# Turned rows of a recommendation kernel laid out tile by tile, with the exp restoring the old order

**Profile.** One profiled execution on the slowest core, in us unless ns is written; L12 is line 12 of the kernel. 1 busy time (PEld: TensorE's weight loads), 2 busy tenths in 40 slices (PEclk: granted clock), 3 DMA queues, 4 the chain that ended last, 5 costly groups with the idle time before them and its releaser, 6 DMA issues.

```text
span 209.6 us, 5878 instructions; the slowest of 8 cores (196.1 to 209.6 us)
## 1 busy us (share of the span) xinstructions
PE 134.7 (64%) x2486; PEld 107.2 (51%) x2486; DVE 116.0 (55%) x324; ACT 114.9 (55%) x229; POOL 74.6 (36%) x72
## 2 busy tenths in 40 slices
PE   0001005690299968787978868779885988979820
PEld 0001004490298647566666656657655766877720
DVE  3099996570772453891582679148278825732300
ACT  2396952680086458529718843870963586485120
POOL 0069903375724543353442526333334400000000
PEclk9999999997559999999999999999999999999955
DMA  3710002566951101510240170143025000000000
GB/s 80 191 46 3 0 0 13 88 82 46 53 158 41 20 22 11 155 38 9 29 166 13 17 162 25 16 71 120 13 21 174 13 9 6 0 6 4 0 3 0
DMA packets 10100, 10.07 MB, mean 48 GB/s; under 512 B 6788, under 2 KB 7092, under 8 KB 10068
## 3 DMA queue, kind: packets, MB, share of 16 engines
q1 hardware_dynamic: 8116, 7.71, 15.1%
q0 software_dynamic: 1952, 1.94, 9.4%
HBM read 9.30 MB, written 0.05 MB: 45 GB/s over the span
## 4 chain that ended last, share of the span: by engine, by line
DVE 25%; PE 25%; ACT 21%; DMA 10%; issue 8%; SPq 3%; POOL 2%; another core or an unknown queue 2%; POOLq 0%; DVEq 0%; ACTq 0%
ACT seq_t L896 18%; PE hot_ps L1023 5%; PE pre L1078 4%; DMA rows<-emb_item,index 4%; PE pre L1069 4%; DVE one_hot L705 4%; DMA constants_in<-constants 4%; DVE rows L728 3%; DVE hidden L603 3%; PE pool_bank L1088 2%; PE turned L1049 2%; DVE mix L695 2%; DVE mix L700 2%; DVE hidden L613 2%; PE pool_bank L1094 2%
## 5 line engine op out<-in xcount | busy, mean ns | idle before, releaser
L463 POOL DMA_INDIRECT rows<-emb_item,index x58 | 60.4, 1041 | 80.3 <-PE pre L1049 25.0
L1023 PE MATMUL hot_ps<-cat_parts,one_hot 128*128 128x96 bf16 x720 | 38.4, 214 | 8.7 <-issue 6.3
L1023 PEld LDWEIGHTS hot_ps<-cat_parts,one_hot 128*128 128x128 bf16 x720 | 34.9, 103 | 13.3 <-issue 10.0
L896 ACT ACTIVATE seq_t<-turned 96x512 f32<-96x512 f32 x30 | 31.6, 1163 | 16.5 <-issue 12.2
L705 DVE TENSOR_SCALAR one_hot<-hot_ids,constants_in 128x512 bf16<-128x512 f16 (+8 forms) x91 | 39.0, 481 | 0.9 <-DMA hot_ids<-hot_cats 0.6
L909 ACT ACTIVATE hidden<-pre,bias_q 128x200 f32<-128x200 f32 x96 | 32.7, 431 | 11.9 <-PE pre L1069 10.6
L1069 PE MATMUL pre<-seq_t,mix 96*32 96x200 f32 x768 | 34.7, 334 | 5.5 <-ACT seq_t L896 5.5
L728 DVE TENSOR_REDUCE rows<-hot_ps 128x160 f32<-128x480 f32 x40 | 25.5, 649 | 16.9 <-PE hot_ps L1023 11.6
L1069 PEld LDWEIGHTS pre<-seq_t,mix 96*32 96x32 f32 x768 | 24.0, 109 | 14.5 <-ACT seq_t L896 6.6
L1049 PE MATMUL turned<-constants_in,rows 128*96 128x128 f32 x128 | 20.1, 297 | 6.9 <-ACT seq_t L896 3.6
L1049 PEld LDWEIGHTS turned<-constants_in,rows 128*96 128x96 f32 x128 | 14.7, 138 | 10.8 <-ACT seq_t L896 6.6
(11 more groups left out here) (145 smaller groups left out, 148.5 us busy)
## 6 DMA issues: line engine op xcount, KB each, us to landing
hot_ids<-hot_cats SPq DMA_DIRECT2D x7, 480.0 KB
hot_ids<-hot_cats SPq DMA_DIRECT2D x7, 320.0 KB, 4.5
rows<-emb_item,index POOLq DMA_INDIRECT x58
weights_in<-weights SPq DMA_DIRECT2D x1, 684.5 KB, 9.3
cat_f<-cat_table SPq DMA_DIRECT2D x1, 496.0 KB, 10.0
probs<-exps SPq DMA_DIRECT2D x28, 3.1 KB
ids_in<-ids SPq DMA_DIRECT2D x1, 200.0 KB, 2.6
constants_in<-constants SPq DMA_DIRECT2D x1, 179.5 KB, 8.0
```

The costliest lines, as they stand in the source:

```text
L463: pool.indirect_dma_start(dst, None, table, bass.IndirectOffsetOnAxis(ap=index.bitcast(U32), axis=0)).then_inc(done, 16 * tiles_done)
L896: nc.scalar.activation(dst, src, ACT.Copy).then_inc(turned_read, 1)
L1023: ins = mm(hot_ps[n % 2][:, i * D:(i + 1) * D], one_hot[half][:, block_at:block_at + P], cat_parts[:, BASES.index(base + j * P)].rearrange ...
```

**Old kernel.**

| | before |
|---|---|
| time, median of 3 runs | 213.87 us (210.72 to 214.74) |
| time of the profiled execution | 211.39 us |
| its span (slowest core) | 209.6 us |
| spans of the 8 cores | 196.1 to 209.6 us |
| TensorE matmul busy | 134.7 us (64%) |
| VectorE busy | 116.0 us (55%) |
| ScalarE busy | 114.9 us (55%) |
| chain that ended last: copies into `seq_t` (L896) | 18% of the span |

**Computes.**

```python
def _attention_pool(seq, tgt, w1, b1, w2, b2):     # seq: (B, 200, 96)
    t = jnp.broadcast_to(tgt[:, None, :], seq.shape)
    cat = jnp.concatenate([seq, t, seq - t, seq * t], axis=-1)
    h = jax.nn.relu(cat @ w1 + b1)
    logits = h @ w2 + b2
    w = jax.nn.softmax(logits, axis=1)
    return jnp.sum(w * seq, axis=1)
```

**Modification.** In `turned_block`, the 200 positions of a sequence in `seq_t` are stored in the order tile, rank (t r) where they were stored rank, tile (r t). Hidden values, scores and logits take over this order. The exp reads the logits as they are and writes its output in the order rank, tile, so everything after it is as it was. Nothing else is changed.

```diff
         def turned_block(u, k):
 
             n = min(TT, T - k * TT)
-            return (seq_t[u % SEQS][:].rearrange("d b (r t) -> d t b r", r=R)[:, k * TT:k * TT + n],
+            return (seq_t[u % SEQS][:].rearrange("d b (t r) -> d t b r", r=R)[:, k * TT:k * TT + n],
                     turn_ring[k % TURN_RING][:, 0:n * P].rearrange("d (t b r) -> d t b r", t=n, b=GB))
...
-                nc.scalar.activation(exps[s][:], logits[s][:], ACT.Exp, bias=neg_max[s][:, 0:1],
+                nc.scalar.activation(exps[s][:].rearrange("p (r t) -> p t r", r=R),
+                                     logits[s][:].rearrange("p (t r) -> p t r", r=R), ACT.Exp, bias=neg_max[s][:, 0:1],
                                      accum_out=total[s][:]).then_inc(exps_ready, 1)
```

**Effect.** Change in run time: -8.1%.

The changed kernel took 192.75 us, median of 10 runs (191.21 to 194.59). The kernel before, run 10 times beside it, took 214.01 us (208.49 to 215.57). The ratio is 0.919 (95% interval 0.909 to 0.929). That ratio leaves out the executions in which one half of the chip was disturbed, so it gives a smaller gain, 8%, than the two medians do. The profiled execution took 191.51 us with a span of 189.7 us, 19.9 us less than the span of before.

What follows compares the result with a forecast made beforehand. Bound: a chain of waits, 17.6 us a unit, 6.0 us of it ScalarE's pass. Saving 13.6 us less the exp's 1.5 us gave about 12 us, 213.9 to 202 us, range 196 to 208.

Steps and rivals of the forecast that it cites:

- A copy falls from 1163 to about 600 ns: ScalarE's 512-element copy into `seq_t`: with runs of eight neighbours about 0.6 us, like the `hot_ids` copy's 596 ns.
- ScalarE's pass over a unit's seven blocks falls from 6.0 to about 3.4 us: ScalarE's copies before the exp: 6.0 to about 3.4 us, with TensorE's 25 transposes (3.0 us) becoming the partner.
- 1.8 us a unit for seven units: Share of the pass's 2.6 us reaching the end in each of seven units; hot-id matmuls used to hide part.
- 1 us in the last unit: Gain in the last unit, where VectorE does three of the blocks: 1 us, within the 13.6 us total.
- The exp costs 0.2 us eight times, 1.5 us: ScalarE's exp writing at 100-byte stride: 200 elements at 0.9 ns more, 0.2 us, eight times, 1.5 us.
- The rival, float32 runs of eight written no faster, 215 us: Copies into `seq_t` gain nothing, only the exp's 1.5 us is added: 215 us; within 2% had chance 0.08.

Runs made afterwards that it cites:

- run 10: Not a label but a count, "run 10 times": the kernel before, unchanged, executed beside the changed kernel; 214.01 us.

**Why the prediction was right, and which term was too small.**

The prediction was 202 us from 213.9, a gain of 12 us, range 196 to 208. Measured were 192.75 us against 214.01, and a ratio of 0.919, a gain of about 17 us. On the 213.87 us from which the prediction set out the ratio gives 196.5 us, just inside the range; the median of 192.75 us lies below it. The direction held, and so did the cost of the stride; the gain per unit was mis-sized, because a second path from the slow copies to TensorE was left out.

**The main cause.** The copies from PSUM into `seq_t` wrote single float32 elements 100 bytes apart and took 1163 ns for 512 elements; with eight neighbours in a row they take 599 ns. The exp of the unit before stands behind the copies on ScalarE, so it comes sooner too. Together this removes 17.8 us of TensorE's waits for the copies and for `spread`, the pooling weights made from the exp (18.5 to 0.7 us), out of a span that fell by 19.9 us.

**A copy falls from 1163 to about 600 ns: right.** It was read off another copy of the same pattern with short runs, which took 596 ns, and came to 599 ns. With runs of only two neighbours it was 654 ns.

The Trainium skill, page "Vector Engine (DVE) Microarchitecture Reference", section 5.2 Measured stream behaviour on trn2, says that a port streams at its full rate only while elements come in runs of at least two adjacent 4-byte words that start on an 8-byte boundary, and that hops between such runs are free. The pairs here start at even positions. VectorE's copies agree (689 ns with pairs, 687 ns with runs of eight), and ScalarE's nearly do, with 0.1 ns an element left over for pairs. The page "SBUF — State Buffer" of the Trainium skill, section Door 1, speaks of 16-byte lines that want at least two hits each; the pairs agree with that too, and do not tell the two accounts apart.

**ScalarE's pass over a unit's seven blocks falls from 6.0 to about 3.4 us, and TensorE's transposes set its pace: right.** From the first copy to the exp it took 3.0 us (134.15 to 137.19 us).

**1.8 us a unit for seven units reach the end, because the category (`hot`) matmuls used to hide part of the pass: this step failed, the term was too small.** From the second to the last unit, a unit fell from 17.9 to 14.8 us, by 3.1 us. There are six such units and not seven: the first brought nothing, as the second began at 73.30 us before and 73.17 us after. The 1.8 us stand for the blocks being ready sooner, and that part was 2.07 us where one unit of each kernel was compared: `hide`, the matmuls that read the blocks, began 4.84 us after the unit's first transpose and not 6.91.

Left out was the second way in which the pass held TensorE back: the exp stands behind the copies on ScalarE, and from it hang the probabilities, their DMA, `spread` and the pooling matmuls. In the same comparison the pooling came another 1.63 us sooner, and of the two paths to it this was the one that ended last. A kernel with the fast copies but the exp held back by 2.7 us, to about where it used to begin, took 214.6 us, as slow as before. TensorE's clock was lower in it (0.83 to 0.91 in four units), which by an estimate from its busy times cost up to 6.7 us; even without that the fast copies by themselves would have brought about 5 us of span at most. A kernel with the old copies but the exp 3.8 us sooner took 210.0 us against 212.6. So neither part pays much alone. That the forecast came as near as it did owes something to luck: it counted only the copies' own path, and by the estimate above more than half of its 12 us would not have come had the exp not moved with them.

**1 us in the last unit: about right.** From its first transpose to the end of the span the last unit took 209.6 - 180.55 = 29.05 us before and 189.7 - 161.69 = 28.01 us after.

**The exp costs 0.2 us eight times, 1.5 us: the size was wrong, and little of it reaches the end.** The exp grew by 299 ns, 1.5 ns for each of 200 elements, and not by 180 ns. But no wait for `spread` is left in the changed kernel's trace, so little of it shows: with the exp in its old form, which leaves the weights in the new order, beside other rows, the kernel took 191.75 us, 1 us less, within the measurement's uncertainty.

**The rival, float32 runs of eight written no faster, 215 us: did not happen.** The copies took 599 ns.

**What to carry to other kernels.**

When ScalarE or VectorE writes single 4-byte elements 100 bytes apart, lay the destination out so that at least two neighbours are written together (two took 654 ns here, eight 599 and single ones 1163), and move the reordering to the smallest tensor on the way: here 25 x 128 elements a partition and unit became fast, and 200 pay.

When you price a slow pass on an in-order engine, price also what queues behind it. Follow each of the waits of the bottleneck engine back to that pass, not only those that name it: here the largest (7.7 us) named VectorE's `spread`, three steps after the pass.

When two paths meet at one wait, shortening one brings little; an experiment for each path by itself shows that. Here the two parts alone brought nothing and 1%, and together 8%.

**What the runs showed of the hardware that was not expected.**

The exp with its writes 100 bytes apart paid 1.5 ns an element ((735 - 436) / 200; 1.3 ns against the 480 ns that its old form took beside the fast copies), more than the copies with the same stride, 1.1 ns ((1163 - 599) / 512). The copies read PSUM and write 96 partitions, the exp reads SBUF and writes 128; no run here tells which of these matters. VectorE's three copies of the last unit sped up as well, from 1085 to 1141 ns down to 687 ns each, so the cost of lone elements is not ScalarE's alone.

TensorE's clock was lowered in a kernel that waited more. With the exp held back behind the relus, TensorE sat idle for 2.42 us ahead of a pooling, and the pooling then ran at a granted clock of 0.50, the lower of the two levels (1.2 GHz), for 2.40 us where it takes 1.32 us at the full clock (stretch, us; busy time and count of PE, PEld, DVE, ACT, POOL; granted clock, DMA share, GB/s):

```profile
143.88:146.20 2.32, 2.32 (x50) 2.02 (x50) 2.32 (x5) 0.00 (x0) 0.00 (x0) 0.50 0.42 171
```

The same came in four units, after waits of 2.39 to 2.44 us; in one of them the slow stretch began behind the pooling. The kernel before waited 1.58 us at the same place and kept a clock of 1.00 in that unit. So these waits on TensorE cost more than their own length.

On one core the changed kernel has one unit of 17.54 us among units of 13.7 to 14.6: there VectorE waited 2.77 us for the category ids, whose DMA took 7.32 us, and the transposes waited 0.99 and 0.89 us for VectorE. The category matmuls behind them ran for 3.65 us, against 2.16 in other units, at a granted clock of 0.56 over their stretch. With TensorE's waits for ScalarE gone, this late transfer shows in the span.
